# Cell scan with 128-column matmuls per batch group, zero-padded stationary operands, a 64-row masked retrieval of half the width and another order of the vector work

## The chip, the cores and the metric

The kernel is one program on one core of a Trainium2 chip. Its time is device microseconds (us) of one execution. Five engines work in it, each with its own in-order stream of instructions: TensorE (PE in the profile, with its weight loads as PEld), VectorE (DVE), ScalarE (ACT), GpSimd (POOL), and SyncE (SP), which here only issues DMAs. Engines wait for each other through semaphores: an instruction increments a counter when it ends, and another engine waits until the counter has reached a number.

## The reference

A chain of eight residual blocks over 16 x 256 tokens of width 128, all in float32: a gated recurrent cell, a feed-forward block, two attention variants, and mixtures of experts among them. The change touches only the recurrent cell, the first of the eight. For each batch element b and each of four blocks n it carries a 32 x 32 state S through 256 time steps:

```python
def step(S, inp):
    logits_t, k_t, v_t, beta_t, q_t = inp
    # uw: top-2 of softmax(logits_t), renormalised;  kn: k_t normalised
    retrieved = jnp.einsum('bnij,bnj->bni', S, kn)
    delta = v_t - retrieved
    outer = delta[..., :, None] * kn[..., None, :]
    S_upd = jnp.tanh(beta_t[..., None] * S + outer)
    w = uw[..., None, None]
    S_new = (1.0 - w) * S + w * S_upd
    Sq = jnp.einsum('bnij,bj->bni', S_new, q_t)
    ...
```

Each step needs the state of the step before, so the 256 steps can't run beside each other; only the 16 batch elements can.

## The kernel before

`cell_stage` (from L1937) runs `cell_prepare` (projections, gates, transposes), `cell_scan` (the 256 steps) and `cell_output`. The scan is what changes.

**State.** S lies as [128, 4, 128]: a partition is one of four batch elements of a group and one j of 32; the second index q is the group of four batch elements; the 128 free elements are block n and row i. The four groups are worked on as two halves h = 0, 1 of two groups each (q = 2h and 2h + 1; x = 0, 1 below is the group within a half), so one operation of a half covers 256 columns. While one half waits for an engine, the other can use it.

**One step of one half.** TensorE's `read` (L2363) multiplies the state by the step's key and query columns, which `build` on GpSimd (L2275) has laid out eight steps ahead in `lhs1`; its result psR has, for each batch element of the two groups, four retrieval rows and one query row: 40 rows of 256 columns, of which only the blocks on a kind of diagonal are wanted. VectorE's `take_read` (L2315) multiplies psR by a 0/1 mask and writes it as the upper 40 rows of `dm`; the rows from 64 on hold the values v, which a DMA has brought. TensorE's `change` is two matmuls into one accumulator psP: the identity times `decay` (L2370, the state already multiplied by its gate), then `lhs2` (the keys as stationary operand) times `dm` (L2375). ScalarE takes the tanh (L2354), VectorE's `weigh` (L2321) multiplies it by the gate, and `update` (L2328) adds `keep` (L2282, GpSimd: (1 - w) times the old state) and writes the new S. `decay_state` (L2307, VectorE) multiplies the new S by beta for the next `change`.

**Order.** Each engine's order is written out by hand. TensorE: `read(t,0)`, `change(t,0)`, `read(t,1)`, `change(t,1)`. VectorE, per step: `decay_state(t,0)`, `weigh(t-1,1)`, `take_read(t,0)`, `update(t-1,1)`, `decay_state(t,1)`, `weigh(t,0)`, `take_read(t,1)`, `update(t,0)`. In this order each half's `take_read` stands behind the other half's `weigh`. A float32 matmul is recorded as two passes, each with a weight load of its own, so the profile counts two PE and two PEld instructions for one matmul.

**Transfers.** Eight steps are a chunk. SP first stores a chunk's query rows (L2249, 4 DMAs), then waits until that chunk's last step is through, and loads the chunk after next into the buffers that it leaves: 4 DMAs of gates (L2226), 16 of keys (L2234) and 8 of values (L2238). Only the first `change` of a chunk waits for keys and values, only its first `decay_state` for the gates.

Of the kernel before, what the change touches and what calls it, by code (L numbers as in the profile page):

```python
# [8 lines left out]
ALU = mybir.AluOpType  # L9
# [1928 lines left out]
def cell_stage(nc, name, X, ident, a):  # L1938


    BL, NS = 4, 32
    FR = BL * NS + 2 * BL
    CH = 8
    kn_dram = nc.dram_tensor(f"{name}_kn", (T, 4, BL, 4, NS), F32, kind="Internal").ap()
    v_dram = nc.dram_tensor(f"{name}_v", (T, 4, 4, BL, NS), F32, kind="Internal").ap()
    gate_dram = nc.dram_tensor(f"{name}_gate", (4, T, 4, FR), F32, kind="Internal").ap()
    sq_dram = nc.dram_tensor(f"{name}_sq", (4, 4, T + CH, BL * NS), F32, kind="Internal").ap()

    with nc.cleanup_on_exit(), ExitStack() as whole:
        out = Stage(nc, whole, name)  # L1950
        sm = out.sb("sm", [P, NT, BL])
        knqT = out.sb("knqT", [P, 4, BL + 1, T + 1])
        lhs2 = out.sb("lhs2", [P, 2, CH, 2, P])
        dm = out.sb("dm", [P, 2, CH, 2, 256])
        cell_prepare(nc, name, X, ident, a, sm, knqT, lhs2, dm, kn_dram, v_dram, gate_dram)
        cell_scan(nc, name, ident, a, knqT, lhs2, dm, kn_dram, v_dram, gate_dram, sq_dram)
        cell_output(nc, name, X, ident, a, sm, sq_dram)
# [219 lines left out]
def cell_scan(nc, name, ident, a, knqT, lhs2, dm, kn_dram, v_dram, gate_dram, sq_dram):  # L2177
# [1 line left out]
    FR = BL * NS + 2 * BL  # L2179
    CH = 8  # L2180
    NCH = T // CH
    ROWS, VAL, DEEP, WIDE, Q = 40, 64, 104, 72, 5
    with nc.cleanup_on_exit(), ExitStack() as ctx:
        st = Stage(nc, ctx, name + "s")
        gate = st.sb("gate", [P, 2, CH, 4, FR])
        lhs1 = [st.sb(f"lhs1_{r}", [P, CH * 2 * ROWS + 32]) for r in range(2)]
        S = st.sb("S", [P, 4, BL * NS])
        decay = st.sb("decay", [P, 4, BL * NS])
        keep = st.sb("keep", [P, 4, BL * NS])
        wt = st.sb("wt", [P, 4, BL * NS])  # L2190
        mask = st.sb("mask", [ROWS, 256])
        own = st.sb("own", [P, 4])
        psR = [st.ps(f"psR{h}", [P, 512]) for h in range(2)]
        psP = [st.ps(f"psP{h}", [P, 512]) for h in range(2)]
# [19 lines left out]
        with nc.Block() as block:  # L2214

            @block.sync
            def _(sp):
                def load(k):
                    r, steps = k % 2, slice(k * CH, (k + 1) * CH)
                    if k > 1:  # L2220
                        for h in range(2):
                            sp.wait_ge(pre_ready[h], (k - 1) * CH)
                            sp.wait_ge(keep_ready[h], (k - 1) * CH)
                            sp.wait_ge(wt_ready[h], (k - 1) * CH)
                    for b in range(4):
                        sp.dma_start(gate[b * 32:(b + 1) * 32, r].rearrange("p s q f -> p (s q f)"),  # L2226
                                     gate_dram[b, steps].rearrange("s q f -> (s q f)").unsqueeze(0)
                                     .to_broadcast([32, CH * 4 * FR])).then_inc(gate_in[r], 16)
                    for x in range(2):
                        for b in range(4):  # L2230
                            src = kn_dram[steps, x:4:2, :, b, :].rearrange("s h n j -> n s h j")
                            for side in range(2):
                                row = side * VAL + x * 20 + b * Q
                                sp.dma_start(lhs2[row:row + BL, r, :, :, b * NS:(b + 1) * NS], src)\  # L2234
                                    .then_inc(rows_in[r], 16)
                        for n in range(BL):
                            row, col = VAL + x * 20 + n, x * 128 + n * NS
                            sp.dma_start(dm[row:row + 3 * Q + 1:Q, r, :, :, col:col + NS],  # L2238
                                         v_dram[steps, x:4:2, :, n, :].rearrange("s h b i -> b s h i"))\
                                .then_inc(rows_in[r], 16)  # L2240

                def store(k, n):
                    r = k % 2
                    for h in range(2):
                        sp.wait_ge(dm_ready[h], k * CH + n)
                    for x in range(2):
                        for h in range(2):
                            row = x * 20 + BL
                            sp.dma_start(sq_dram[2 * h + x, :, k * CH:k * CH + n],  # L2249
                                         dm[row:row + 3 * Q + 1:Q, r, 0:n, h, x * 128:(x + 1) * 128])\  # L2250
                                .then_inc(sq_out[r], 16)

                sp.dma_start(mask[:], a["a_mask"]).then_inc(loaded, 16)
                sp.dma_start(own[:], a["a_own"]).then_inc(loaded, 16)
                load(0)
                load(1)
                for k in range(NCH):
                    store(k, CH)
                    if k + 2 < NCH:
                        load(k + 2)  # L2260
                store(NCH, 1)
                sp.wait_ge(sq_out[0], 16 * OUT_DMAS * (NCH // 2 + 1))
                sp.wait_ge(sq_out[1], 16 * OUT_DMAS * (NCH // 2))

            @block.gpsimd
            def _(pool):
                g = nc.gpsimd

                def build(t):
                    k, s = t // CH, t % CH  # L2270
                    if s == 0 and k > 1:
                        for h in range(2):
                            pool.wait_ge(r_ready[h], (k - 1) * CH)
                    dst = lhs1[k % 2][:, s * 80:(s + 1) * 80].rearrange("p (q b n) -> p q b n", q=4, b=4)
                    g.tensor_tensor(dst, knqT[:, :, :, t].unsqueeze(2).to_broadcast([P, 4, 4, BL + 1]),  # L2275
                                    own[:].unsqueeze(1).unsqueeze(3).to_broadcast([P, 4, 4, BL + 1]), ALU.mult)\
                        .then_inc(lhs1_ready, 1)
# [21 lines left out]
            def _(dve):  # L2299
# [10 lines left out]
                def take_read(t, h):  # L2310
                    k, s = t // CH, t % CH
                    if s == 0 and k > 1:
                        dve.wait_ge(sq_out[k % 2], 16 * OUT_DMAS * (k // 2))
                    dve.wait_ge(r_ready[h], t + 1)
                    v.tensor_tensor(dm[0:ROWS, k % 2, s, h], psR[h][0:ROWS, 0:256], mask[:], ALU.mult)\  # L2315
                        .then_inc(dm_ready[h], 1)

                def weigh(t, h):
# [13 lines left out]
                dve.wait_ge(loaded, 32)  # L2332
                for t in range(T):
                    decay_state(t, 0)
                    if t:
                        weigh(t - 1, 1)
                    take_read(t, 0)
                    if t:
                        update(t - 1, 1)
                    decay_state(t, 1)  # L2340
                    weigh(t, 0)
                    take_read(t, 1)
                    update(t, 0)
                weigh(T - 1, 1)
                take_read(T, 0)
                update(T - 1, 1)
                take_read(T, 1)

# [8 lines left out]
            def _(pe):  # L2357
                def read(t, h):
                    k, s = t // CH, t % CH
                    pe.wait_ge(lhs1_ready, 2 + min(t // CH * CH + CH, T + 1))  # L2360
                    pe.wait_ge(s_ready[h], t + 1)
                    at = s * 80 + h * ROWS
                    nc.tensor.matmul(psR[h][0:WIDE, 0:256], lhs1[k % 2][:, at:at + WIDE],  # L2363
                                     half(S, h).rearrange("p q f -> p (q f)"), start=True, stop=True)\
                        .then_inc(r_ready[h], 1)

                def change(t, h):
                    k, s = t // CH, t % CH
                    pe.wait_ge(decay_ready[h], t + 1)
                    nc.tensor.matmul(psP[h][:, 0:256], ident[:], half(decay, h).rearrange("p q f -> p (q f)"),  # L2370
                                     start=True, stop=False)
                    if s == 0 and h == 0:
                        pe.wait_ge(rows_in[k % 2], 16 * ROW_DMAS * (k // 2 + 1))
                    pe.wait_ge(dm_ready[h], t + 1)
                    nc.tensor.matmul(psP[h][:, 0:256], lhs2[0:DEEP, k % 2, s, h], dm[0:DEEP, k % 2, s, h],  # L2375
                                     start=False, stop=True).then_inc(pre_ready[h], 1)

                for t in range(T):
                    for h in range(2):
# [111 lines left out]
def lay_cell(i, a, rows):  # L2491
# [5 lines left out]
                                  i[L + "W_q"], i[L + "W_router"]]).T  # L2497
    a["a_bbeta"] = rows(i[L + "b_beta"].reshape(-1))
    a["a_lower"] = rows(np.tril(np.ones((4, 4), np.float32), -1))
    mask = np.zeros((2, 4, 5, 2, 4, 32), np.float32)  # L2500
    for x in range(2):
        for n in range(4):
            mask[x, :, n, x, n] = 1
        mask[x, :, 4, x] = 1
    a["a_mask"] = mask.reshape(40, 256)
    a["a_own"] = np.repeat(np.eye(4, dtype=np.float32), 32, axis=0)
    a["a_wout"] = i[L + "W_out"].T

# [96 lines left out]
```

## Time and profile before

| | |
|---|---|
| median of 3 runs | 3378.11 us (3372.27 to 3386.69) |
| the profiled execution | 3373.57 us; its span from first to last instruction 3371.3 us |
| busy over the span | PE 69%, PEld 46%, DVE 60%, ACT 32%, POOL 30% |
| the scan | from 114 us (first `decay_state`) to 1120 us (last `take_read`) of the span |
| DMA | 155 MB, 46 GB/s over the span |

The profile page cuts the span into 40 slices; the scan is slices 2 to 13, in which TensorE and VectorE are both busy seven to eight tenths of the time and neither is full. That is the mark of a chain that goes to and fro between engines. The views used below are: busy time in chosen stretches, who waited for whom, the instructions in order of time, and groups of instructions of one form. In the order of time a line gives start, length, engine, line, operation, output and inputs, shape, count, and in brackets the idle time of the engine just before with what ended it. Several instructions that follow each other closely are drawn together; then the length is from the start of the first to the end of the last.

### The profile page before, as it was taken

Reading aid. Unit: us, or ns where it says so; the run is one execution under the profiler, and the core shown is the slowest. Engines: PE = TensorE matmul, PEld = TensorE weight load, DVE = VectorE, ACT = ScalarE, POOL = GpSimd, SP = SyncE. Lnnn points to the kernel's source line nnn. Section 1 sums busy time; section 2 is a strip of 40 time slices with the busy share of each in tenths; the row PEclk is TensorE's granted clock in tenths of the full one; section 3 lists DMA queues with packets and bytes.
Section 4 is the critical chain, followed back from the end, with each engine's and each line's share of the span. In section 5 each row is a group of like instructions: output and inputs, shape, how many; then the busy total and the mean of one; then the engine's idle time right before and its main releaser. Section 6 shows DMA issues by size and latency. Waiting matters only on the chain. (4 is left out here: it accounts for less than half of the span.)

```text
span 3371.3 us, 50722 instructions
## 1 busy us (share of the span) xinstructions
PE 2332.2 (69%) x18150; PEld 1534.0 (46%) x18150; DVE 2016.3 (60%) x4546; ACT 1062.9 (32%) x1939; POOL 995.1 (30%) x1651
## 2 busy tenths in 40 slices
PE   4588888888888577999996768992065278740364
PEld 2344444444444354666663555771044145520243
DVE  4477777777777645666663454648822267649321
ACT  3111111111111233555553233751022146620222
POOL 1233334343343211111110021000066465400465
PEclk9799999999999687999997886986567579965666
DMA  2533433443443100000000000001055200010453
GB/s 65 127 72 79 89 81 69 89 87 69 82 88 62 40 10 1 2 2 2 2 2 8 14 7 2 4 4 50 20 113 108 63 3 4 4 51 0 94 103 68
DMA packets 229153, 155.03 MB, mean 46 GB/s; under 512 B 119450, under 2 KB 219058, under 8 KB 224818
## 3 DMA queue, kind: packets, MB, share of 16 engines
q1 hardware_dynamic: 203570, 135.06, 17.9%
q0 software_dynamic: 16896, 12.60, 2.8%
q10 hardware_dynamic: 8448, 4.20, 0.4%
q8 instruction: 149, 2.44, 0.3%
q14 instruction: 90, 0.74, 0.1%
HBM read 127.57 MB, written 23.21 MB: 45 GB/s over the span
## 5 line engine op out<-in xcount | busy, mean ns | idle before, releaser
L2282 POOL TENSOR_TENSOR cell1s_keep<-cell1s_S,cell1s_gate 128x256 f32<-128x256 f32 x512 | 315.3, 616 | 617.1 <-DVE cell1s_decay L2307 617.1
L2375 PE MATMUL cell1s_psP<-cell_dm,cell_lhs 104*128 104x256 f32 x1024 | 358.1, 431 | 200.1 <-DVE cell_dm L2315 193.2
L2354 ACT ACTIVATE cell1s_psU<-cell1s_psP 128x256 f32<-128x256 f32 x512 | 188.4, 368 | 836.6 <-PE cell1s_psP L2375 836.6
L2321 DVE TENSOR_TENSOR cell1s_wt<-cell1s_psU,cell1s_gate 128x256 f32<-128x256 f32 x512 | 217.6, 425 | 214.4 <-ACT cell1s_psU L2354 214.4
L2375 PEld LDWEIGHTS cell1s_psP<-cell_dm,cell_lhs 104*128 104x128 f32 x1024 | 152.9, 188 | 405.1 <-DVE cell_dm L2315 371.3
L2363 PE MATMUL cell1s_psR<-cell1s_S,cell1s_lhs 128*72 128x256 f32 x1028 | 308.5, 381 | 14.5 <-POOL cell1s_lhs L2275 13.2
L2370 PE MATMUL cell1s_psP<-cell1s_decay,ident 128*128 128x256 f32 x1024 | 305.5, 380 | 8.4 <-DVE cell1s_decay L2307 8.4
L798 DVE TENSOR_REDUCE cluster_nmax<-cluster_psQ 128x2 f32<-128x512 f32 x256 | 165.1, 687 | 160.2 <-PE cluster_psQ L989 159.3
L2307 DVE TENSOR_TENSOR cell1s_decay<-cell1s_S,cell1s_gate 128x256 f32<-128x256 f32 x512 | 217.7, 425 | 33.0 <-DMA cell1s_gate<-cell_gate 13.2
L2370 PEld LDWEIGHTS cell1s_psP<-cell1s_decay,ident 128*128 128x128 f32 x1024 | 188.9, 188 | 66.1 <-DVE cell1s_decay L2307 14.7
L2315 DVE TENSOR_TENSOR cell_dm<-cell1s_psR,cell1s_mask 40x256 f32<-40x256 f32 x514 | 208.3, 405 | 1.0 <-PE cell1s_psR L2363 0.9
L2328 DVE TENSOR_TENSOR cell1s_S<-cell1s_wt,cell1s_keep 128x256 f32<-128x256 f32 x512 | 207.8, 406 | 0.0
L748 POOL TENSOR_TENSOR cluster_slots<-cluster_ce,cluster_crec 128x512 f32<-128x512 f32 x64 | 67.0, 1048 | 390.0 <-DVE cluster_crec L792 389.9
L2363 PEld LDWEIGHTS cell1s_psR<-cell1s_S,cell1s_lhs 128*72 128x72 f32 x1028 | 146.6, 143 | 68.0 <-POOL cell1s_lhs L2275 13.5
L1630 DVE TENSOR_REDUCE causal_nmax<-causal_psQ 128x2 f32<-128x512 f32 (+1 forms) x192 | 123.6, 686 | 70.3 <-PE causal_psQ L1783 68.1
L887 ACT ACTIVATE cluster_prob<-cluster_psK 128x1024 f32<-128x1024 f32 x128 | 131.0, 1023 | 101.3 <-PE cluster_psK L1003 101.3
L1003 PE MATMUL cluster_psK<-cluster_strips 41*128 41x256 f32 x1024 | 148.2, 409 | 4.2 <-ACT cluster_prob L887 2.5
L989 PE MATMUL cluster_psQ<-cluster_strips 40*128 40x256 f32 x1024 | 137.4, 387 | 3.6 <-DVE cluster_nmax L798 2.1
L575 DVE TENSOR_TENSOR moe8e_pre<-moe8e_psH,moe8e_b 128x512 f32<-128x512 f32 x48 | 33.2, 692 | 166.9 <-PE moe8e_psH L596 166.9
L1213 DVE TENSOR_REDUCE rows_nmax<-rows_psQ 128x4 f32<-128x512 f32 x128 | 82.5, 687 | 82.3 <-PE rows_psQ L1361 82.3
L575 DVE TENSOR_TENSOR moe6e_pre<-moe6e_psH,moe6e_b 128x512 f32<-128x512 f32 x48 | 33.2, 692 | 160.2 <-PE moe6e_psH L596 160.2
L1691 ACT ACTIVATE causal_prob<-causal_psK 128x1024 f32<-128x1024 f32 x96 | 98.2, 1023 | 44.7 <-PE causal_psK L1806 44.6
(469 smaller groups left out, 4954.7 us busy)
## 6 DMA issues: line engine op xcount, KB each, us to landing
cell1s_gate<-cell_gate SPq DMA_DIRECT2D x128, 544.0 KB, 8.5
moe6e_w<-in_m_w SPq DMA_DIRECT2D x48, 256.0 KB, 2.7
moe8e_w<-in_m_w SPq DMA_DIRECT2D x48, 256.0 KB, 2.8
cell_lhs<-cell_kn SPq DMA_DIRECT2D x512, 8.0 KB
cell_dm<-cell_v SPq DMA_DIRECT2D x256, 8.0 KB
moe6e_w<-in_m_w SPq DMA_DIRECT2D x48, 64.0 KB, 2.8
moe8e_w<-in_m_w SPq DMA_DIRECT2D x48, 64.0 KB, 3.0
cell_v<-cell1p_raw SPq DMA_DIRECT2D x8, 256.0 KB, 2.5
```

What stands on the lines that cost most here:

```text
L798: v.tensor_reduce(nmax[:, i % 2, :, b, n], psQ[:, b].rearrange("p (t k) -> p t k", t=2), AX, ALU.max, negate=True).then_inc(max_ready, 1)
L989: last = mm(psQ[:, r, t * 2 * P:(t + 1) * 2 * P], strips[rows, i % STRIPS, 0, n, t * P:(t + 1) * P], strips[rows, i % STRIPS, 1, n], start ...
L1003: last = mm(psK[:, r, t * 2 * P:(t + 1) * 2 * P], strips[rows, i % STRIPS, 1, n, t * P:(t + 1) * P], strips[rows, i % STRIPS, 0, n], start ...
L2282: g.tensor_tensor(half(keep, h).rearrange("p q (n i) -> p q n i", n=BL), half(S, h).rearrange("p q (n i) -> p q n i", n=BL), om.unsqueeze( ...
L2307: v.tensor_tensor(half(decay, h), half(S, h), gate[:, r, t % CH, 2 * h:2 * h + 2, 0:BL * NS], ALU.mult).then_inc(decay_ready[h], 1)
L2315: v.tensor_tensor(dm[0:ROWS, k % 2, s, h], psR[h][0:ROWS, 0:256], mask[:], ALU.mult)\
L2321: v.tensor_tensor(half(wt, h).rearrange("p q (n i) -> p q n i", n=BL), psU[h][:, 0:256].rearrange("p (q n i) -> p q n i", q=2, n=BL), w.un ...
L2328: v.tensor_tensor(half(S, h), half(wt, h), half(keep, h), ALU.add).then_inc(s_ready[h], 1)
L2354: nc.scalar.activation(psU[h][:, 0:256], psP[h][:, 0:256], ACT.Tanh).then_inc(u_ready[h], 1)
L2363: nc.tensor.matmul(psR[h][0:WIDE, 0:256], lhs1[k % 2][:, at:at + WIDE], half(S, h).rearrange("p q f -> p (q f)"), start=True, stop=True)\
L2370: nc.tensor.matmul(psP[h][:, 0:256], ident[:], half(decay, h).rearrange("p q f -> p (q f)"), start=True, stop=False)
L2375: nc.tensor.matmul(psP[h][:, 0:256], lhs2[0:DEEP, k % 2, s, h], dm[0:DEEP, k % 2, s, h], start=False, stop=True).then_inc(pre_ready[h], 1)
```

## The change

The two groups of a half are taken apart on TensorE. `read` becomes two matmuls of 128 columns, one for each group, that add into the same 128 columns of psR: the stationary operand for group x = 1 begins 32 columns earlier, so that its 20 rows come out at rows 32 to 51 and those of x = 0 at rows 0 to 19; the columns between are zeros of the padded `lhs1`, now 72 columns for each group. `take_read` then masks 64 x 128 in place of 40 x 256. The last part of `change` becomes two matmuls of 128 columns with 116 rows, into either half of psP's 256 columns; both use the same `dm`, and `lhs2` has zeros in the rows of the other group. `lhs2` doubles to 4096 elements for each of two buffers, `dm` halves to 2048; the numbers, sizes and order of the DMAs stay. On VectorE `take_read(t,0)` goes ahead of `weigh(t-1,1)`; the other half's `take_read(t,1)` stays behind `weigh(t,0)`.

```diff
-        lhs2 = out.sb("lhs2", [P, 2, CH, 2, P])
-        dm = out.sb("dm", [P, 2, CH, 2, 256])
+        lhs2 = out.sb("lhs2", [P, 2, CH, 2, 2, P])
+        dm = out.sb("dm", [P, 2, CH, 2, P])
...
-    ROWS, VAL, DEEP, WIDE, Q = 40, 64, 104, 72, 5
+    STRIP, VAL, PART, DEEP, WIDE, Q = 32, 64, 20, 116, 72, 5
...
-        lhs1 = [st.sb(f"lhs1_{r}", [P, CH * 2 * ROWS + 32]) for r in range(2)]
+        lhs1 = [st.sb(f"lhs1_{r}", [P, CH * 4 * WIDE]) for r in range(2)]
...
-        mask = st.sb("mask", [ROWS, 256])
+        mask = st.sb("mask", [2 * STRIP, P])
...
-                                row = side * VAL + x * 20 + b * Q
-                                sp.dma_start(lhs2[row:row + BL, r, :, :, b * NS:(b + 1) * NS], src)\
+                                row = side * VAL + x * STRIP + b * Q
+                                sp.dma_start(lhs2[row:row + BL, r, :, :, x, b * NS:(b + 1) * NS], src)\
...
-                            row, col = VAL + x * 20 + n, x * 128 + n * NS
+                            row, col = VAL + x * STRIP + n, n * NS
...
-                            row = x * 20 + BL
+                            row = x * STRIP + BL
                             sp.dma_start(sq_dram[2 * h + x, :, k * CH:k * CH + n],
-                                         dm[row:row + 3 * Q + 1:Q, r, 0:n, h, x * 128:(x + 1) * 128])\
+                                         dm[row:row + 3 * Q + 1:Q, r, 0:n, h])\
...
-                    dst = lhs1[k % 2][:, s * 80:(s + 1) * 80].rearrange("p (q b n) -> p q b n", q=4, b=4)
+                    dst = lhs1[k % 2][:, s * 4 * WIDE:(s + 1) * 4 * WIDE].rearrange("p (q w) -> p q w", q=4)
+                    dst = dst[:, :, 0:PART].rearrange("p q (b n) -> p q b n", b=4)
...
-                    v.tensor_tensor(dm[0:ROWS, k % 2, s, h], psR[h][0:ROWS, 0:256], mask[:], ALU.mult)\
+                    v.tensor_tensor(dm[0:2 * STRIP, k % 2, s, h], psR[h][0:2 * STRIP, 0:P], mask[:], ALU.mult)\
...
                 for t in range(T):
                     decay_state(t, 0)
+                    take_read(t, 0)
                     if t:
                         weigh(t - 1, 1)
-                    take_read(t, 0)
-                    if t:
                         update(t - 1, 1)
                     decay_state(t, 1)
                     weigh(t, 0)
                     take_read(t, 1)
                     update(t, 0)
+                take_read(T, 0)
                 weigh(T - 1, 1)
-                take_read(T, 0)
                 update(T - 1, 1)
                 take_read(T, 1)
...
-                    at = s * 80 + h * ROWS
-                    nc.tensor.matmul(psR[h][0:WIDE, 0:256], lhs1[k % 2][:, at:at + WIDE],
-                                     half(S, h).rearrange("p q f -> p (q f)"), start=True, stop=True)\
-                        .then_inc(r_ready[h], 1)
+                    for x in range(2):
+                        at = (s * 4 + 2 * h + x) * WIDE - x * STRIP
+                        last = nc.tensor.matmul(psR[h][0:WIDE, 0:P], lhs1[k % 2][:, at:at + WIDE], S[:, 2 * h + x],
+                                                start=x == 0, stop=x == 1)
+                    last.then_inc(r_ready[h], 1)
...
-                    nc.tensor.matmul(psP[h][:, 0:256], lhs2[0:DEEP, k % 2, s, h], dm[0:DEEP, k % 2, s, h],
-                                     start=False, stop=True).then_inc(pre_ready[h], 1)
+                    for x in range(2):
+                        last = nc.tensor.matmul(psP[h][:, x * P:(x + 1) * P], lhs2[0:DEEP, k % 2, s, h, x],
+                                                dm[0:DEEP, k % 2, s, h], start=False, stop=x == 1)
+                    last.then_inc(pre_ready[h], 1)
```

The mask that the host lays out follows the new shape.

## Rows read from the trace of the kernel before

**Rows 1.** Busy time in two stretches: mid-scan and a feed-forward block; PEclk is granted clock.
```profile
core 0: us, PE busy (x) PEld busy (x) DVE busy (x) ACT busy (x) POOL busy (x), PEclk, DMA share, GB/s
600.00:700.00 100.00, 80.69 (x311) 49.23 (x312) 77.34 (x206) 19.07 (x52) 39.80 (x78) 1.00 0.39 79
1229.00:1232.70 3.70, 3.70 (x36) 3.70 (x35) 0.00 (x0) 3.09 (x5) 0.00 (x0) 1.00 0.00 0
```

**Rows 2.** Who waited for whom, 200 to 1000 us; total us, times, longest.
```profile
ACT cell1s_psU L2354 <- PE cell1s_psP L2375: 648.6, 412, 1.8
...
PEld cell1s_psP L2375 <- DVE cell_dm L2315: 299.3, 386, 0.8
```

**Rows 3.** Order of time in mid-scan, all engines.
```profile
601.43 0.41 DVE L2315 TENSOR_TENSOR cell_dm<-cell1s_psR,cell1s_mask 40x256 f32<-40x256 f32 x1
...
601.76 0.41 DVE L2328 TENSOR_TENSOR cell1s_S<-cell1s_wt,cell1s_keep 128x256 f32<-128x256 f32 x1
...
601.89 0.70 PE L2375 MATMUL cell1s_psP<-cell_dm,cell_lhs 104*128 104x256 f32 x2 [0.37 <-DVE cell_dm L2315]
602.21 0.42 DVE L2307 TENSOR_TENSOR cell1s_decay<-cell1s_S,cell1s_gate 128x256 f32<-128x256 f32 x1
...
602.43 0.60 PE L2363 MATMUL cell1s_psR<-cell1s_S,cell1s_lhs 128*72 128x256 f32 x2
602.63 0.37 ACT L2354 ACTIVATE cell1s_psU<-cell1s_psP 128x256 f32<-128x256 f32 x1 [1.57 <-PE cell1s_psP L2375]
...
602.71 0.62 POOL L2282 TENSOR_TENSOR cell1s_keep<-cell1s_S,cell1s_gate 128x256 f32<-128x256 f32 x1 [1.00 <-DVE cell1s_decay L2307]
...
603.03 0.43 DVE L2321 TENSOR_TENSOR cell1s_wt<-cell1s_psU,cell1s_gate 128x256 f32<-128x256 f32 x1 [0.40 <-ACT cell1s_psU L2354]
603.37 0.41 DVE L2315 TENSOR_TENSOR cell_dm<-cell1s_psR,cell1s_mask 40x256 f32<-40x256 f32 x1
```

**Rows 4.** Order of time in a feed-forward block: 16 matmuls of 128 columns, TensorE alone.
```profile
1229.08 3.74 PE L288 MATMUL ffn_psZ<-ffn_w,ffn_yT 128*128 128x128 f32 x32
```

**Rows 5.** Groups of one form, 1190 to 1260 us: busy us, mean ns.
```profile
L288 PE MATMUL ffn_psZ<-ffn_w,ffn_yT 128*128 128x128 f32 x256 | 29.7, 275 | 0.0
L288 PEld LDWEIGHTS ffn_psZ<-ffn_w,ffn_yT 128*128 128x128 f32 x256 | 29.2, 192 | 0.5 <-issue 0.5
```

**Rows 6.** Groups of one form, whole span: VectorE from PSUM, two widths.
```profile
L1615 DVE TENSOR_TENSOR causal_qk<-causal_psA,causal_bqkv 128x256 f32<-128x256 f32 x32 | 13.4, 418 | 11.4 <-PE causal_psA L1739 11.4
...
L1204 DVE TENSOR_TENSOR rows_values<-rows_psA,rows_bqkv 128x128 f32<-128x128 f32 x32 | 9.0, 281 | 0.0
```

**Rows 7.** Order of time at the scan's end, where the last read starts on an idle TensorE.
```profile
1118.41 0.41 DVE L2328 TENSOR_TENSOR cell1s_S<-cell1s_wt,cell1s_keep 128x256 f32<-128x256 f32 x1
1118.93 0.20 PEld L2363 LDWEIGHTS cell1s_psR<-cell1s_S,cell1s_lhs 128*72 128x72 f32 x2 [1.65 <-issue]
...
1119.69 0.42 DVE L2315 TENSOR_TENSOR cell_dm<-cell1s_psR,cell1s_mask 40x256 f32<-40x256 f32 x1 [0.88 <-PE cell1s_psR L2363]
```

**Rows 8.** SyncE's queue over one chunk, first and last DMAs.
```profile
588.29 2.51 SPq L2249 DMA_DIRECT2D cell_sq<-cell_dm  x4
...
608.44 2.58 SPq L2238 DMA_DIRECT2D cell_dm<-cell_v  x4
```

**Rows 9.** SyncE's own waits, 200 to 1000 us.
```profile
SPq L2245 <- DVE cell_dm L2315: 207.3, 26, 8.5
```

**Rows 10.** Order of time at the scan's start.
```profile
100.27 1.25 POOL L2287 MEMSET cell1s_lhs<- 128x672 f32 x2 [78.17 <-POOLq L1963]
...
102.46 2.55 POOL L2275 TENSOR_TENSOR cell1s_lhs<-cell_knqT,cell1s_own 128x80 f32<-128x80 f32 x8 [0.94 <-DMA cell1s_own<-in_a_own]
...
114.11 0.42 DVE L2307 TENSOR_TENSOR cell1s_decay<-cell1s_S,cell1s_gate 128x256 f32<-128x256 f32 x1 [13.17 <-DMA cell1s_gate<-cell_gate]
...
118.36 3.01 SPq L2238 DMA_DIRECT2D cell_dm<-cell_v  x4
...
122.74 1.22 PE L2375 MATMUL cell1s_psP<-cell_dm,cell_lhs 104*128 104x256 f32 x2 [6.92 <-DMA cell_dm<-cell_v]
```

More of the change, by code:

```diff
@@ L2499, in lay_cell @@
     a["a_lower"] = rows(np.tril(np.ones((4, 4), np.float32), -1))
[L2500 to L2505, printed above, removed]
+    mask = np.zeros((2, 32, 128), np.float32)
+    mask[:, :20] = np.tile(np.concatenate([np.kron(np.eye(4), np.ones((1, 32))), np.ones((1, 128))]), (4, 1))
+    a["a_mask"] = mask.reshape(64, 128)
     a["a_own"] = np.repeat(np.eye(4, dtype=np.float32), 32, axis=0)
```

## The prediction

> **What bounds the kernel now.** I first read the page's 40 slices: in the scan (slices 2 to 13, 1006 us of the span) no engine is full. Busy time by stretch says the same: mid-scan TensorE is busy 80.7 of 100 us and VectorE 77.3, at a granted clock of 1.00, which is 2.4 GHz [rows 1]. So a chain bounds it, and the waits show its links: ScalarE waits for the last matmul of `change`, TensorE's weight load for `take_read` [rows 2].
>
> In order of time the chain is this [rows 3]. `take_read` starts at 601.43 and ends 0.41 later; the last matmul of `change` starts at 601.89 (0.05 on) and lasts 0.70; tanh starts at 602.63 (0.04 on), lasts 0.37; `weigh` starts at 603.03 (0.03 on); the next `take_read`, of the other half, starts 0.34 later at 603.37, behind it in VectorE's order. Sum 0.41 + 0.05 + 0.70 + 0.04 + 0.37 + 0.03 + 0.34 = 1.94 us, exactly the distance of the two `take_read`s. So the halves, meant to overlap, are strung one behind the other by VectorE's order: a step costs 2 x 1.94 = 3.88 us, and 256 steps 993 us.
>
> The `read` that the second `take_read` needs runs from 602.43 to 603.03 [rows 3], so it was there 0.34 us before it was used: that is the slack which the new order can take.
>
> **The change part by part.** I write R for `take_read`, W for `weigh`, U for `update`, 0 and 1 for the half.
>
> *TensorE's splits.* One float32 matmul of 256 columns is two passes; two of 128 are four. Two passes of 256 span 0.60, so with a load in front of an idle engine 0.70: the first pass flows 0.10 after its load starts [rows 3]. What four short passes cost no scan row shows. The nearest rows are the feed-forward block, same clock [rows 1], also 128 x 128 weights changed at each pass: 32 passes span 3.74 [rows 4], one lasts 0.275 [rows 5], so (3.74 - 0.275) / 31 = 0.112 apart. Four span 3 x 0.112 + 0.275 = 0.61 against 0.60: no gain, 0.01 lost; they leave the array after 4 x 0.112 = 0.45. The bounds of the distance: below 0.108, the flow of 128 columns without any load beside it (two passes of 256 columns span 2c + 0.275 + c = 0.60, so c = 0.108); above, no overlap of load and pass at all (the slower rival). I take 0.112, the same shape.
>
> Here a rule speaks against the change. The rows show loads that last 0.192 us each while passes follow at 0.112 [rows 4, 5], so each load runs beside a pass. The Trainium skill, "TensorE: Matmul & The Clock Gate", Part 3, says that loads overlap with running matmuls only when their row groups differ; these all use the same rows. By that rule each pass would pay for its load, which is the slower rival below. The trace disagrees with it in that block, and the same page's Part 2 allows a load into a background buffer.
>
> *The narrow R.* 64 x 128 instead of 40 x 256. At 128 and 256 columns the same form costs 0.281 and 0.418 [rows 6]: 0.137 less, so R costs 0.41 - 0.14 = 0.27, and hands on after 0.19 (0.33 between R and U before, 0.41 long, so 0.08 overlap [rows 3]). Bounds: 0.20 (half, as if there were no fixed part) to 0.41 (no gain). I take 0.27, by the two rows, which have the fixed part in them.
>
> *The new order.* R0 goes ahead of W1 and U1. It no longer waits for W1, but W1 and U1 now follow each other directly, and U1 needs W1's output: 0.43 + 0.04 (the distance from U's end to `decay_state`, which waits for it [rows 3]) = 0.47 instead of 0.34. Queued behind R0 on VectorE, should it wait for its read, are W1, U1 and through U1 the other half's read. So I add up the whole new loop, from one R1 to the next R1:
>
> - R1 to the loads of `change`: 0.27 + 0.05 = 0.32; first pass 0.10 later, 0.42; array free after 0.45 more, 0.87.
> - `read(t,0)` is queued behind it. Its state (U0) is long there: U0 starts at 0.19, ends 0.60. It runs 0.61, to 1.48; R0 starts 0.04 later, 1.52.
> - W1 could start at about 0.42 + 0.61 + 0.04 + 0.37 + 0.03 = 1.47, so R0 holds it up: it starts at 1.52 + 0.19 = 1.71, U1 at 2.18, ends 2.59.
> - `read(t,1)` now finds TensorE idle (`change(t,0)` leaves the array at 1.52 + 0.32 + 0.10 + 0.45 = 2.39), so U1's whole latency shows. At the scan's end this is seen: U ends at 1118.82, the load starts at 1118.93, 0.11 on, and R at 1119.69, 0.76 after the load [rows 7]. That R also waited for a store, as each first step of a chunk does. Without it I get 0.06 from load to pass (two loads of about 0.14 span 0.20) + 0.61 + 0.04 = 0.71. So R1 comes at 2.59 + 0.11 + 0.71 = 3.41, or 3.46 with 0.76.
> - The other way to R1 is through `change(t,0)`: loads at 1.84, end 2.55, tanh 2.59 to 2.96, W0 2.99, R1 3.33. Late by less, so U1 and its read are what is late next.
>
> I take 3.42 us a step against 3.88, so 0.46 less.
>
> *Covered parts.* `keep` for half 0 starts some 0.1 after `decay_state` and takes 0.62 [rows 3]; U0 is over 2 us later, so it hides. `build` takes 2.55 / 8 = 0.32 [rows 10], twice 0.62 plus 0.32 is 1.56 of GpSimd's 3.42. The zeroing of `lhs1` grows from 672 to 2304 columns: 1.25 x 2304 / 672 = 4.3 us, 3.0 more before the first read, covered by the wait for the first gates, which ends at 114.11, while the builds ended at 105.01 [rows 10]; uncovered it would cost those 3 us. The memsets of `lhs2` and `dm` trade sizes.
>
> *Transfers.* SP's DMAs per chunk are the same in number and bytes. Store and loads take from 588.29 to 611.02, 22.7 us [rows 8]; the last lands some 1.4 us after (issue ends 121.37, matmul starts 122.74 [rows 10]). A chunk of eight steps falls from 31.0 to 27.4 us, and SP's spare time, 207.3 / 26 = 8.0 us a chunk [rows 9], to about 4.4. Hidden, with 3 us in hand after landing: priced at nothing.
>
> *Sum.* The first two steps are bound by the first keys and values and a low clock (0.70 takes 1.22 [rows 10]), so 254 steps x 0.46 = 117 us. The profiled execution was 3373.6; 3373.6 - 117 = 3257. The median of the runs shown lies 4.5 us above that execution, 0.13%, and I leave it.
>
> **The rivals.**
>
> *The transfers become late.* For it: SP's spare time halves, and DMA engines are busy 0.39 of the time [rows 1] in bursts. Against: 3 us stay. If a load grew by 6 us under the denser traffic, a chunk would be about 30 us: gain 32 x 1 = 32 us, 3341.
>
> *Loads don't quite hide in short bursts.* If passes followed at the loads' own recorded length, 0.19 for 128 columns, 0.14 for 72, the loop gets 4 x 0.08 + 6 x 0.03 = 0.50 longer, 3.92: 254 x 0.04 = 10 us slower than 3373.6, which is no change that shows, 3384. For it: no scan row shows a burst of four. Against: rows 4.
>
> *The slower one: load and pass strictly in turn.* Place: the ten pass distances in the loop (four of `change(t-1,1)`, three in each `read`). Each would be load plus pass, 0.215 for 128 columns and 0.17 for 72: 4 x 0.10 + 6 x 0.058 = 0.75 more, 4.17 a step: 254 x 0.29 = 74 us slower, 3447. It decides from a distance of 0.112 + 0.46 / 10 = 0.158 on. For it: the rule above, and that a burst begins on an empty array. Against: 16 full-height matmuls at 0.112 [rows 4].
>
> *The edits do less.* Were R not cheaper (0.41), two links lengthen by 0.14 each: 3.70, gain 254 x 0.18 = 46 us, 3328. Should the order help but U1's way be as late as W1's was, it is the same loop that I summed.
>
> **How the numbers follow.** Forecast, with its small errors (distance 0.108 to 0.13, R 0.25 to 0.29: 3.33, where the other way to R1 takes over, to 3.64): gain 140 to 61 us, 3234 to 3313; chance 0.76. R no cheaper or transfers late, 3313 to 3345: 0.10. Loads half hidden, about 3384: 0.05. Strictly in turn, 3447: 0.09. The range 3230 to 3332 leaves out the last two and part of the second. A difference of 0.5%, 17 us, is about what a measurement of this kernel can tell from none. Faster: 0.76 + 0.10 = 0.86; the same 0.05; slower 0.09.
>
> **What would show it.** In the changed profile: `take_read` at 0.27 and four passes of the last `change` in about 0.71 from an idle start; `take_read(t,0)` ahead of `weigh(t-1,1)` by 0.19; VectorE now waiting for psR (L2363's `read`), hardly for psU in half 1; steps 3.42 apart, unevenly split (1.52 from R1 to R0, 1.90 from R0 to R1); no wait of TensorE for keys and values after the first chunk. Wrong would be passes more than 0.13 apart, a `read` that waits long after its state, gate or key DMAs that end waits in every chunk, or a granted clock below 1.00 in mid-scan.

## The result and the profile after

The changed kernel takes 3266.5 us (median of 4 runs, 3262.7 to 3270.2) against 3377.6 us: ratio 0.967, 95% interval 0.9654 to 0.9687. 3257 was forecast, with 3230 to 3332 as range. The profiled execution took 3270.2 us, its span 3268.0.

Busy time in the same stretch as in [rows 1]: TensorE and VectorE are both fuller, and the granted clock is still 1.00, its upper level, 2.4 GHz.
```profile
600.00:700.00 100.00, 94.91 (x586) 70.03 (x585) 83.71 (x235) 21.34 (x58) 45.06 (x88) 1.00 0.43 87
```

One step of the changed kernel in order of time, from one `take_read` of half 1 to the next; it answers to [rows 3].
```profile
599.56 0.61 POOL L2283 TENSOR_TENSOR cell1s_keep<-cell1s_S,cell1s_gate 128x256 f32<-128x256 f32 x1 [1.04 <-DVE cell1s_decay L2308]
...
599.83 0.28 DVE L2316 TENSOR_TENSOR cell_dm<-cell1s_psR,cell1s_mask 64x128 f32<-64x128 f32 x1
600.04 0.41 DVE L2329 TENSOR_TENSOR cell1s_S<-cell1s_wt,cell1s_keep 128x256 f32<-128x256 f32 x1
...
600.17 0.71 PE L2377 MATMUL cell1s_psP<-cell_dm,cell_lhs 116*128 116x128 f32 x4
...
600.72 0.60 PE L2364 MATMUL cell1s_psR<-cell1s_S,cell1s_lhs 128*72 128x128 f32 x4
...
601.36 0.28 DVE L2316 TENSOR_TENSOR cell_dm<-cell1s_psR,cell1s_mask 64x128 f32<-64x128 f32 x1 [0.45 <-PE cell1s_psR L2364]
...
601.56 0.35 POOL L2276 TENSOR_TENSOR cell1s_lhs<-cell_knqT,cell1s_own 128x80 f32<-128x80 f32 x1
601.56 0.41 DVE L2322 TENSOR_TENSOR cell1s_wt<-cell1s_psU,cell1s_gate 128x256 f32<-128x256 f32 x1
...
601.69 0.71 PE L2377 MATMUL cell1s_psP<-cell_dm,cell_lhs 116*128 116x128 f32 x4
602.00 0.43 DVE L2329 TENSOR_TENSOR cell1s_S<-cell1s_wt,cell1s_keep 128x256 f32<-128x256 f32 x1
602.44 0.37 ACT L2354 ACTIVATE cell1s_psU<-cell1s_psP 128x256 f32<-128x256 f32 x1 [1.16 <-PE cell1s_psP L2377]
...
602.54 0.42 PEld L2364 LDWEIGHTS cell1s_psR<-cell1s_S,cell1s_lhs 128*72 128x72 f32 x4 [0.33 <-issue]
...
602.84 0.42 DVE L2322 TENSOR_TENSOR cell1s_wt<-cell1s_psU,cell1s_gate 128x256 f32<-128x256 f32 x1
...
603.24 0.28 DVE L2316 TENSOR_TENSOR cell_dm<-cell1s_psR,cell1s_mask 64x128 f32<-64x128 f32 x1
```
R1 to R1 is 603.24 - 599.83 = 3.41 us, where 3.88 was: 1.53 to R0 and 1.88 from there. The last read waits for U1, which ends at 602.43; its load starts at 602.54 (the profile names no releaser there and says "issue"), and R1 comes 0.70 later, when the result is there. W0, the operation ahead of R1 in VectorE's order, had started 0.40 before R1.

Who waited for whom, 200 to 950 us; it answers to [rows 2].
```profile
ACT cell1s_psU L2354 <- PE cell1s_psP L2377: 588.8, 437, 1.7
...
PEld cell1s_psP L2377 <- DVE cell_dm L2316: 141.2, 409, 0.4
DVE cell_dm L2316 <- PE cell1s_psR L2364: 97.5, 219, 0.5
```
Before, over 200 to 1000 us, VectorE's own wait in that list was the one for the tanh:
```profile
DVE cell1s_wt L2321 <- ACT cell1s_psU L2354: 164.5, 412, 0.5
```
It is gone; in its place VectorE waits for the read, 219 times, once a step (0.45 each: that is R0).

SyncE's own waits in that stretch, which answer to [rows 9]: 117.3 / 28 = 4.2 us a chunk.
```profile
SPq L2245 <- DVE cell_dm L2316: 117.3, 28, 4.8
```

### The profile page after: what moved, and what is told of

It reads as the page before. It is cut to its first block and busy times, and to the rows that moved or that the text cites. A ratio compares the mean times of both kernels' runs of the same rounds, so it can differ in the third digit from the quotient of the medians.

```text
span 3268.0 us, 54826 instructions
## 1 busy us (share of the span) xinstructions
PE 2381.4 (73%) x20202; PEld 1671.8 (51%) x20202; DVE 1980.5 (61%) x4546; ACT 1063.3 (33%) x1939; POOL 998.2 (31%) x1651
## 5 line engine op out<-in xcount | busy, mean ns | idle before, releaser
L2377 PE MATMUL cell1s_psP<-cell_dm,cell_lhs 116*128 116x128 f32 x2048 | 364.1, 300 | 10.2 <-DMA cell_dm<-cell_v 6.9
L2377 PEld LDWEIGHTS cell1s_psP<-cell_dm,cell_lhs 116*128 116x128 f32 x2048 | 267.6, 190 | 187.7 <-DVE cell_dm L2316 165.5
L2364 PE MATMUL cell1s_psR<-cell1s_S,cell1s_lhs 128*72 128x128 f32 x2056 | 317.3, 277 | 58.8 <-DVE cell1s_S L2329 39.8
L2364 PEld LDWEIGHTS cell1s_psR<-cell1s_S,cell1s_lhs 128*72 128x72 f32 x2056 | 231.1, 143 | 100.7 <-issue 84.3
L2329 DVE TENSOR_TENSOR cell1s_S<-cell1s_wt,cell1s_keep 128x256 f32<-128x256 f32 x512 | 214.8, 420 | 9.3 <-issue 0.2
L2316 DVE TENSOR_TENSOR cell_dm<-cell1s_psR,cell1s_mask 64x128 f32<-64x128 f32 x514 | 145.4, 283 | 115.7 <-PE cell1s_psR L2364 115.6
L2371 PEld LDWEIGHTS cell1s_psP<-cell1s_decay,ident 128*128 128x128 f32 x1024 | 153.7, 190 | 7.0 <-DVE cell1s_decay L2308 7.0
L1003 PEld LDWEIGHTS cluster_psK<-cluster_strips 41*128 41x128 f32 x1024 | 89.7, 189 | 49.0 <-issue 34.6
```

Of the source, the lines that this page charges most:

```text
L1003: last = mm(psK[:, r, t * 2 * P:(t + 1) * 2 * P], strips[rows, i % STRIPS, 1, n, t * P:(t + 1) * P], strips[rows, i % STRIPS, 0, n], start ...
L2316: v.tensor_tensor(dm[0:2 * STRIP, k % 2, s, h], psR[h][0:2 * STRIP, 0:P], mask[:], ALU.mult)\
L2329: v.tensor_tensor(half(S, h), half(wt, h), half(keep, h), ALU.add).then_inc(s_ready[h], 1)
L2364: last = nc.tensor.matmul(psR[h][0:WIDE, 0:P], lhs1[k % 2][:, at:at + WIDE], S[:, 2 * h + x], start=x == 0, stop=x == 1)
L2377: last = nc.tensor.matmul(psP[h][:, x * P:(x + 1) * P], lhs2[0:DEEP, k % 2, s, h, x], dm[0:DEEP, k % 2, s, h], start=False, stop=x == 1)
```

## The experiments

A step's time below is the distance of two `take_read`s of one half in mid-scan; for the kernel before it is 3.88 us. The kernel before was run again beside each group, so ratios compare best: 3376.9 us beside the first three, 3378.3 beside the next four, 3375.1 beside `all_parts`, 3373.6 beside the last two.

| run | median us | ratio to before, 95% | step us | step expected (theory A; act_build and no_build: H) |
|---|---|---|---|---|
| the change | 3266.5 | 0.967 (0.9654 to 0.9687) | 3.41 | 3.42 |
| order_only | 3322.1 | 0.9838 (0.9821 to 0.9854) | 3.66 | 3.65 |
| split_only | 3313.5 | 0.9815 (0.9799 to 0.9831) | 3.64 | 3.64 |
| both_ahead | 3352.5 | 0.9933 (0.9916 to 0.995) | 3.77 | 3.80 |
| w1_half | 3240.1 | 0.9599 (0.9583 to 0.9614) | 3.34 | 3.33 |
| w0_half | 3258.9 | 0.9647 (0.9632 to 0.9662) | 3.41 | 3.41 |
| after_again | 3261.6 | 0.9654 (0.9641 to 0.9667) | 3.41 | 3.41 |
| update_parts | 3241.2 | 0.9603 (0.959 to 0.9616) | 3.34 | 3.33 |
| all_parts | 3235.6 | 0.959 (0.9575 to 0.9605) | 3.32 | 3.21 to 3.23 |
| act_build | 3203.8 | 0.9504 (0.949 to 0.9519) | 3.21 | 3.22 |
| no_build | 3256.7 | 0.9657 (0.9641 to 0.9673) | 3.41 | 3.41 |

**order_only: the order without the narrow matmuls.**
```diff
 (kernel before)
                     decay_state(t, 0)
+                    take_read(t, 0)
                     if t:
                         weigh(t - 1, 1)
-                    take_read(t, 0)
-                    if t:
                         update(t - 1, 1)
...
```


> The kernel before with the new VectorE order alone (take_read(t,0) ahead of weigh(t-1,1)); matmuls and take_read stay 256 columns wide. Theory A (the loop summed in the prediction, with 0.41 for take_read and 0.70 and 0.60 for the wide matmuls): R1 to change 0.46, its first pass 0.56, array free 0.99, read ends 1.59, R0 1.63, W1 1.96, U1 2.43, ends 2.84, load 2.95, R1 at 3.65 a step against 3.88: 0.23 x 254 = 58 us, 3320. Rival B (the narrower take_read is all of it, the order gives nothing): 3378, no change. Rival C (the order is all of it): 3266, as the whole change.

VectorE in order of time:
```profile
601.18 0.42 DVE L2315 TENSOR_TENSOR cell_dm<-cell1s_psR,cell1s_mask 40x256 f32<-40x256 f32 x1
...
602.82 0.42 DVE L2315 TENSOR_TENSOR cell_dm<-cell1s_psR,cell1s_mask 40x256 f32<-40x256 f32 x1 [0.43 <-PE cell1s_psR L2362]
...
603.60 0.42 DVE L2328 TENSOR_TENSOR cell1s_S<-cell1s_wt,cell1s_keep 128x256 f32<-128x256 f32 x1
...
604.84 0.42 DVE L2315 TENSOR_TENSOR cell_dm<-cell1s_psR,cell1s_mask 40x256 f32<-40x256 f32 x1
```
R1 to R1 is 3.66, R0 1.64 after R1 (1.63 forecast), U1 at 2.42 (2.43). Rivals B and C fall: the order alone takes 0.22 off a step, which is neither nothing nor all.

**split_only: the narrow matmuls without the order** (the reverse of that edit, in the changed kernel).

> The changed kernel with VectorE's old order: the 128-column matmuls and the 64 x 128 take_read alone. Theory A: the loop of before, take_read 0.28 + 0.05 + 0.71 + 0.04 + 0.37 + 0.03 + 0.34 = 1.82 for a half, 3.64 a step: 0.24 x 254 = 61 us, 3317. Rival B (the narrower take_read is all of it): 3266. Rival C (the order is all of it): 3378.

VectorE in order of time:
```profile
599.78 0.27 DVE L2316 TENSOR_TENSOR cell_dm<-cell1s_psR,cell1s_mask 64x128 f32<-64x128 f32 x1
...
601.26 0.42 DVE L2322 TENSOR_TENSOR cell1s_wt<-cell1s_psU,cell1s_gate 128x256 f32<-128x256 f32 x1 [0.41 <-ACT cell1s_psU L2355]
601.60 0.27 DVE L2316 TENSOR_TENSOR cell_dm<-cell1s_psR,cell1s_mask 64x128 f32<-64x128 f32 x1
```
The old chain stands, tanh wait and all: 1.82 a half for 1.94, with R at 0.27 for 0.41 and the split matmuls at 0.71 for 0.70. The two parts give 0.22 and 0.24 a step, together 0.46; the whole change gives 3.88 - 3.41 = 0.47, so they add up.

**both_ahead: R1 ahead of W0 too.**
```diff
 (changed kernel)
                     decay_state(t, 1)
+                    take_read(t, 1)
                     weigh(t, 0)
-                    take_read(t, 1)
                     update(t, 0)
```


> The changed kernel with take_read(t,1) ahead of weigh(t,0) too, so both halves read first. Theory A (update must come early enough for the other half's read): each half then costs R to W 0.20 + W to U 0.47 + U 0.41 + 0.11 to the load + 0.71 to the next R = 1.90, 3.80 a step against 3.41: 254 x 0.39 = 99 us slower than the changed kernel, 3365. Rival D (a take_read that no longer stands behind weigh is worth the same in either half, so a second one gives again what the first gave): the order's share of 50 to 58 us once more, about 3212.

VectorE in order of time:
```profile
600.08 0.28 DVE L2316 TENSOR_TENSOR cell_dm<-cell1s_psR,cell1s_mask 64x128 f32<-64x128 f32 x1 [0.35 <-PE cell1s_psR L2364]
600.28 0.41 DVE L2322 TENSOR_TENSOR cell1s_wt<-cell1s_psU,cell1s_gate 128x256 f32<-128x256 f32 x1
600.73 0.42 DVE L2329 TENSOR_TENSOR cell1s_S<-cell1s_wt,cell1s_keep 128x256 f32<-128x256 f32 x1
...
601.96 0.28 DVE L2316 TENSOR_TENSOR cell_dm<-cell1s_psR,cell1s_mask 64x128 f32<-64x128 f32 x1 [0.35 <-PE cell1s_psR L2364]
```
Each half now waits for its read, and a half costs 1.88: R to W 0.20, W to U 0.45, U and its read 1.23. Slower than the change by 86 us, where 99 were forecast; rival D falls. What the order buys is not that a read goes first. In the changed kernel W0 stays ahead of R1, so U0 follows R1 after 0.21 and the next read of half 0 has its state early; here every U comes 0.65 after its R, and its read is waited for in both halves.

**w1_half and w0_half: which way closes the loop.** `weigh` of one half on 128 columns; these kernels leave out the gate product of that half's second group.
```diff
 (changed kernel, w1_half; w0_half has h == 0)
-                    w = gate[:, t // CH % 2, t % CH, 2 * h:2 * h + 2, BL * NS:BL * NS + BL]
...
+                    n = 1 if h == 1 else 2
+                    w = gate[:, t // CH % 2, t % CH, 2 * h:2 * h + n, BL * NS:BL * NS + BL]
...
```


> The changed kernel with weigh of half 1 on 128 of its 256 columns; the gate product of that half's second group is left out (its wt stays zero). Theory A (the loop is closed by U1 and its read at 3.41 a step, the way through change(t,0), tanh and W0 follows at 3.33): W1 gets 0.13 shorter, and 0.08 of it shows before the other way takes over: 3.33 a step, 254 x 0.08 = 20 us below the changed kernel, 3246. Rival E (the way through tanh and W0 closes the loop): 3266, no change. Rival F (only one way exists): the whole 0.13, 33 us, 3233.

> The changed kernel with weigh of half 0 on 128 of its 256 columns; the gate product of that half's second group is left out (its wt stays zero). Theory A: W0 is not on the way that closes the loop: 3266, within 5 us. Rival E (the way through tanh and W0 closes it): 0.13 a step, 33 us less, 3233.

VectorE in order of time, w1_half:
```profile
600.38 0.42 DVE L2323 TENSOR_TENSOR cell1s_wt<-cell1s_psU,cell1s_gate 128x256 f32<-128x256 f32 x1
600.72 0.27 DVE L2316 TENSOR_TENSOR cell_dm<-cell1s_psR,cell1s_mask 64x128 f32<-64x128 f32 x1
...
604.06 0.27 DVE L2316 TENSOR_TENSOR cell_dm<-cell1s_psR,cell1s_mask 64x128 f32<-64x128 f32 x1
```
The same for w0_half:
```profile
599.34 0.28 DVE L2316 TENSOR_TENSOR cell_dm<-cell1s_psR,cell1s_mask 64x128 f32<-64x128 f32 x1
...
602.36 0.29 DVE L2323 TENSOR_TENSOR cell1s_wt<-cell1s_psU,cell1s_gate 128x128 f32<-128x128 f32 x1
602.75 0.28 DVE L2316 TENSOR_TENSOR cell_dm<-cell1s_psR,cell1s_mask 64x128 f32<-64x128 f32 x1
```
With W1 shorter a step falls to 3.34 and no further, and R1 follows W0 by 0.34, VectorE's own distance, where it came 0.40 after W0 in the changed kernel: the other way has taken over. A shorter W0 changes no step (3.41; 3258.9 us against 3261.6 of after_again beside it). Rivals E and F fall.

**update_parts: the same gain with nothing left out**, and **after_again**. The first matmul of `read(t,1)` now waits for the update of its own group alone, the second for the other.
```diff
 (changed kernel)
+                def advance(t):
+                    weigh_part(t, 0)
+                    weigh_part(t, 1)
+                    update_part(t, 0)
+                    update_part(t, 1)
...
                     if t:
-                        weigh(t - 1, 1)
-                        update(t - 1, 1)
+                        advance(t - 1)
...
+                        if h:
+                            pe.wait_ge(s_ready[1], 2 * t + x + 1)
...
```


> The changed kernel with weigh and update of half 1 taken apart by group: W1a, W1b, U1a, U1b of 128 columns each, and the first matmul of read(t,1) waits for U1a alone, the second for U1b. Nothing is left out. Theory A: U1b waits for W1b, which ended while U1a ran; U1b ends about when U1 did, but the read's first passes start some 0.2 earlier, so that way falls from 3.41 to about 3.22 a step and the way through tanh and W0, 3.33, is the bound: 20 us below the changed kernel, 3246. Rival G (VectorE's own time counts: two more instructions with some 0.14 of fixed cost each a step, partly overlapped): 15 to 40 us slower than the changed kernel, 3281 to 3306.

> The changed kernel once more, beside the others on one chip: 3262 to 3270, as its first runs. Its scan should again be 116 us shorter than the scan of before; where the whole time falls by less, the stretch behind the scan shows by how much it wanders from run to run.

Groups of one form in update_parts, 200 to 900 us:
```profile
L2329 DVE TENSOR_TENSOR cell1s_S<-cell1s_wt,cell1s_keep 128x256 f32<-128x256 f32 x209 | 100.3, 480 | 0.0
```
20 us below after_again, the changed kernel run beside it, as expected; rival G falls. after_again itself came to 3261.6, just under the 3262 to 3270 expected, with a scan of 881 us as in the first profile. One thing was not expected: `update` of half 0, untouched, takes 0.48 where it took 0.41. In time it now runs beside GpSimd's `keep` of half 1:
```profile
600.20 0.61 POOL L2283 TENSOR_TENSOR cell1s_keep<-cell1s_S,cell1s_gate 128x256 f32<-128x256 f32 x1 [0.97 <-DVE cell1s_decay L2308]
...
600.60 0.49 DVE L2329 TENSOR_TENSOR cell1s_S<-cell1s_wt,cell1s_keep 128x256 f32<-128x256 f32 x1
```

**all_parts: half 0 in parts as well.**
```diff
 (update_parts)
...
-                    weigh(t, 0)
+                    weigh_part(t, 0, 0)
                     take_read(t, 1)
-                    update(t, 0)
+                    weigh_part(t, 0, 1)
+                    update_part(t, 0, 0)
+                    update_part(t, 0, 1)
...
```


> As update_parts, but both halves are taken apart by group: weigh and update of half 0 too are two operations of 128 columns, and VectorE's order is D0, R0, W1a, W1b, U1a, U1b, D1, W0a, R1, W0b, U0a, U0b, so that R1 stands behind only the first 128 columns of W0. Nothing is left out. Theory A (two ways of nearly the same length through a step): the way through tanh and W0, which closes the loop of update_parts at 3.34, gets 0.13 shorter; the way through U1 stays at about 3.2, and U0a, U0b end in time for the read's first and second matmul: 3.21 to 3.23 a step, 254 x 0.12 = 30 us below update_parts, 3211 (SyncE then has 25.8 - 22.7 = 3 us to spare in a chunk). Rival G (VectorE's own time counts): two more instructions bring back 15 to 40 us, 3256 to 3281. Rival H (updates beside a GpSimd operation are stretched from 0.41 to 0.49, as in update_parts, and U0a starts while GpSimd writes keep): 0.05 to 0.08 a step of the 0.12 is lost, 3222 to 3231.

Only 0.02 of the expected 0.12 came (3.34 to 3.32). In order of time, the two updates drawn together:
```profile
601.04 0.36 POOL L2276 TENSOR_TENSOR cell1s_lhs<-cell_knqT,cell1s_own 128x80 f32<-128x80 f32 x1
601.16 0.59 DVE L2331 TENSOR_TENSOR cell1s_S<-cell1s_wt,cell1s_keep 128x128 f32<-128x128 f32 x2
```
`decay_state(t,0)` comes later, so GpSimd's `keep` and behind it `build` do too, and `build` now lies beside U1a: 0.59 for both parts. A narrower view gives the first part alone; it takes 0.39:
```profile
601.16 0.39 DVE L2331 TENSOR_TENSOR cell1s_S<-cell1s_wt,cell1s_keep 128x128 f32<-128x128 f32 x1
```
Theory A's loop had left that out; rival H named the kind, not the place nor the size.

**act_build and no_build: is it GpSimd?**
```diff
 (all_parts; GpSimd's build(t + CH) goes away for the steps after the first eight)
+                    for b in range(4):
+                        nc.scalar.activation(dst[b * NS:(b + 1) * NS, :, b * Q:(b + 1) * Q],
+                                             knqT[b * NS:(b + 1) * NS, :, :, t], ACT.Copy).then_inc(lhs1_ready, 1)
...
```


> As all_parts, but lhs1 for the later steps is laid by ScalarE, as four copies of 32 partitions x 20 columns behind the tanh of half 0, in place of one GpSimd operation; GpSimd does only keep. Nothing is left out. In all_parts the two updates of half 1 took 0.59 together beside GpSimd's build, 0.11 more than in update_parts (0.48), and that is nearly the 0.12 that all_parts was to gain. Theory H (a VectorE operation whose operands all lie in SBUF is stretched while GpSimd works, and build is what stretches U1): U1a and U1b go back to 0.48 together, a step falls from 3.325 to about 3.22, 254 x 0.11 = 28 us below all_parts, 3208. Rival I (all_parts is held by the identity matmul, which now waits for a later decay_state(t,0) and stands ahead of change's last part; the stretch is not on the way): 3236, within 6 us. Rival J (four copies of some 0.25 hold up the next tanh): 15 us or more slower than all_parts, over 3250.

> The changed kernel without GpSimd's build for the steps after the first eight; the keys and queries of these steps are left out (the reads use stale columns). In the changed kernel build runs beside weigh, whose input lies in PSUM. Theory H (only VectorE operations with all operands in SBUF are stretched by GpSimd): no change, 3.41 a step, 3262 to 3267. Rival K (GpSimd's work stretches VectorE whatever it reads): a step gets 0.05 or more shorter, 3250 or less.

In order of time, act_build:
```profile
601.45 0.48 DVE L2329 TENSOR_TENSOR cell1s_S<-cell1s_wt,cell1s_keep 128x128 f32<-128x128 f32 x2
601.84 0.42 PEld L2383 LDWEIGHTS cell1s_psR<-cell1s_S,cell1s_lhs 128*72 128x72 f32 x4
...
602.33 1.01 ACT L2364 ACTIVATE cell1s_lhs<-cell_knqT 32x20 f32<-32x20 f32 x4
```
U1a and U1b take 0.48 again and a step 3.21: theory H's loop. Rivals I and J fall: the identity matmul's new wait is still in act_build's list of waits,
```profile
PEld cell1s_psP L2390 <- DVE cell1s_decay L2306: 68.1, 400, 0.5
```
about as often as in all_parts (386 times), and holds up nothing.

One more rival stands in all_parts' own list of waits, with GpSimd's `build` named as what the read of half 1 waits for, and act_build takes that away too:
```profile
PEld cell1s_psR L2372 <- POOL cell1s_lhs L2276: 44.9, 184, 0.3
```
In order of time that load is
```profile
601.66 0.42 PEld L2372 LDWEIGHTS cell1s_psR<-cell1s_S,cell1s_lhs 128*72 128x72 f32 x4 [0.25 <-POOL cell1s_lhs L2276]
```
It is no real wait. By the code a read needs only the builds of its own chunk, all laid out by the end of the chunk before, and the load starts 0.11 to 0.12 after U1a's end in both kernels: 601.66 after 601.16 + 0.39 in all_parts, 601.84 after 601.45 + 0.27 in act_build. So it waits for U1a, and it is U1a that got longer.

no_build leaves out, in the changed kernel, the `build` that lies beside `weigh` (601.56 above), and with it the keys and queries of the later steps; it changes no step: 3.41, with `weigh` as long as it was.
```profile
601.99 0.41 DVE L2320 TENSOR_TENSOR cell1s_wt<-cell1s_psU,cell1s_gate 128x256 f32<-128x256 f32 x1
```
Its time, 3256.7 us, lies between H's 3262 to 3267 and K's 3250 or less. The step decides, and so does the scan as a whole, 882 us where after_again's takes 881: its profiled execution is shorter in the stretch behind the scan, 2247.8 us for 2257.7. K falls.

So GpSimd's work does not stretch VectorE whatever it does. Of VectorE's operations that lie beside it, only `update` gets longer, which reads both inputs from SBUF; R and W read one of theirs from PSUM. (`decay_state`, with both inputs in SBUF too, never lies beside GpSimd's work here, so that it is the inputs rests on `update` alone.) The Trainium skill, "SBUF — State Buffer", section "SBUF: two separate sides", says that a VectorE operation with two SBUF inputs and a GpSimd one contend for a shared pair of ports, and that the loser blocks fully. The runs agree on which operations are hit. How far the block goes they don't settle: an `update` that starts 0.13 before the recorded end of GpSimd's operation loses nothing (600.04 in the changed kernel, beside `keep` from 599.56), one that starts 0.21 before it loses 0.07 (update_parts), U1a with 0.24 loses 0.11. An estimate from these three: a full block that ends some 0.13 us before GpSimd's recorded end would give all of them, but spans on GpSimd are rough, and no run tests it.

act_build is the fastest version: 0.9504 of the time before, where the change gives 0.9654 to 0.967.

## Why the prediction was right

- **What bound the kernel before.** The chain of 1.94 us a half through VectorE's order. split_only, with R narrower and the matmuls split but the old order, keeps that chain and takes 1.82, the sum with these links replaced.
- **Four short passes cost 0.61, 0.71 from an idle start.** Measured 0.60 and 0.71. Loads did hide: four passes of 116 rows, with loads on the same array rows, span 0.71. The slower rival fell; it would have made these 0.10 + 3 x 0.215 + 0.275 = 1.02. The rule that stood beside it (the Trainium skill, "TensorE: Matmul & The Clock Gate", Part 3: loads overlap only with other row groups) does not fit these 0.71 either.
- **R at 0.27, and the loop link by link.** R measured 0.28. R0 comes at 1.53 (1.52 forecast), W1 at 1.73 (1.71), U1 at 2.17 (2.18), the load behind it at 2.71 (2.70), R1 at 3.41 (3.41). That the sum is exact is in part luck: single links were off by up to 0.03 (R1 to the loads 0.34 for 0.32, W1 to U1 0.44 for 0.47) and cancel.
- **What is late next.** U1 and its read, with the way through tanh 0.08 behind: w1_half shows both, for 0.07 came of a link made 0.13 shorter, and w0_half shows that tanh's way was not it. TensorE itself, busy 94.91 of 100 us, is not the bound: with the same matmuls act_build's step is 3.21.
- **Covered parts.** The longer zeroing is seen (3.97 us; 4.3 forecast), and the wait for the gates still ends 13.9 us after the zeroing starts, as before (115.59 - 101.68 = 13.91; 114.11 - 100.27 = 13.84 [rows 10]):
```profile
101.68 3.97 POOL L2288 MEMSET cell1s_lhs<- 128x2304 f32 x2 [79.40 <-POOLq L1963]
...
115.59 0.43 DVE L2308 TENSOR_TENSOR cell1s_decay<-cell1s_S,cell1s_gate 128x256 f32<-128x256 f32 x1 [13.24 <-DMA cell1s_gate<-cell_gate]
...
124.16 1.22 PE L2377 MATMUL cell1s_psP<-cell_dm,cell_lhs 116*128 116x128 f32 x4 [6.87 <-DMA cell_dm<-cell_v]
```
- **Transfers.** SyncE's spare time fell to 4.2 us a chunk (4.4 forecast), and no wait for keys or values appears in mid-scan. In act_build, at 3.21 us a step, it still was enough: no such wait there either.
- **The sum.** 117 us were to go. From the first key-bound matmul to the last R the scan took 1119.69 - 122.74 = 997 us [rows 7, 10], now 1004.97 - 124.16 = 881 (its last R, from the end of the trace's scan, stands below): 116 less.
```profile
1004.97 0.28 DVE L2316 TENSOR_TENSOR cell_dm<-cell1s_psR,cell1s_mask 64x128 f32<-64x128 f32 x1 [0.88 <-PE cell1s_psR L2364]
```

**Where 3266 differs from 3257.** The profiled executions differ by 103 us, not 116. 1.4 us lie ahead of the scan's first key-bound matmul (124.16 for 122.74), and 11.4 behind the scan, where the code is the same: 3371.3 - 1119.7 = 2251.6 us before, 3268.0 - 1005.0 = 2263.0 after. That stretch has 14922 matmul passes in each, VectorE and ScalarE are as busy as before, and TensorE is busy 17 us longer at a mean granted clock of 0.77 for 0.78 (a mean of its two levels, 0.5 and 1.0, that is 1.2 and 2.4 GHz). Before, after, and act_build, the shortest:
```profile
1119.70:3371.30 2251.60, 1481.23 (x14922) 1018.86 (x14922) 1198.16 (x2371) 835.01 (x1363) 586.13 (x870) 0.78 0.13 29
1005.00:3268.00 2263.00, 1498.28 (x14922) 1028.56 (x14922) 1197.85 (x2371) 835.42 (x1363) 586.28 (x870) 0.77 0.13 29
956.00:3198.20 2242.20, 1472.36 (x14922) 1011.82 (x14922) 1197.69 (x2371) 835.09 (x1363) 586.13 (x870) 0.78 0.13 29
```
Over the profiled executions of all kernels here, whose code behind the scan is one and the same, that stretch took from 2242.3 us (act_build) to 2263.0, and the changed kernel's second profile 2257.7. So it wanders by more than the 9 us that the forecast missed. The forecast had also taken one execution of before, 4 us under its median, as its base; between medians, the second run of the changed kernel is 3378.3 - 3261.6 = 116.7 us below the kernel before, where 117 were forecast, and the first 111. Whether the change moves that stretch for good, for instance by the moment at which the clock falls, no run here settles: the two profiles of the changed kernel and that of w0_half are the longest (2257.5 to 2263.0), but no_build's, behind a scan as long, took 2247.8.

## What to carry to other kernels

Where two halves of a recurrence share in-order engines, write the loop down link by link, from an operation to its next self, through every queue it stands in; with durations from rows the sum was right to 0.03 us a step for five of six versions that leave nothing out (the change, order_only, split_only, both_ahead, update_parts); the sixth, all_parts, missed what stood beside it on another engine. Look for the second longest way too: it caps what the next edit can give, and an edit that pays nothing in one place (a shorter W0: 3.41) can pay once the other way is cut (from update_parts to act_build, 3.34 to 3.21). An operation moved into the time of another engine has to be looked up again in the profile, because its own length may change there. And a releaser that a profile names is an inference: the wait for `build` in all_parts was none.

## What had not been expected of the hardware

- VectorE's `update`, with both inputs in SBUF, goes from 0.41 to 0.48 us beside a GpSimd operation, and two of 128 columns from 0.48 to 0.59 together; `take_read` and `weigh`, with one input in PSUM, stay as they are (0.28; 0.41 to 0.42). In the kernel before, the `update`s of [rows 3] lay clear of GpSimd's work, and in the changed kernel one lies beside only the last 0.13 us of a `keep` and takes 0.41, so neither trace could show it.
- ScalarE's copies of 32 partitions x 20 columns take 0.24 us each, four in 1.01, between two tanhs, and lengthen no step: 3.21, where 3.22 was expected without any cost for them.
